# Scoring and softmax two units ahead in the first, rotary half of a fused attention and mixture-of-experts kernel

## What was changed

From step 2 on, step n of the rotary half scores unit n+2 in place of n+1, and its mask, exponential, inverse and normalising go with it. Step 2 does this for two units, 3 and 4, and step 30 for none; from step 31 on everything is one unit ahead as before. A third slot of probabilities, and of their maxima, sums and inverses, holds the unit in between. The query's projection runs three units ahead, with two of them in step 1. The pieces of keys move by a step, and so do the preparation of their weights. On VectorE, ScalarE and GpSimd the order within a step changes: both VectorE parts of the query's rotation come ahead of the last tile's mask, the last inverses come later, and GpSimd makes the low part of the query between the normalising of the first two tiles and that of the last two.

```diff
@@ -58,6 +58,7 @@
 
 
     XN_UNITS = (0, 1, 4, 5)
+    AHEAD = 2
 
     def chunks_of(n):
 
@@ -66,18 +67,44 @@
         if n == -1:
             return [("VT", 0), ("Qrope", 1), ("Vx", 0)]
         v, c1, found = n + 2, n // 4 + 1, []
-        if v < HALF:
+        if n < AHEAD:
             found.append(("Qrope", v))
-        elif v < UNITS:
+        elif v + 1 < HALF:
+            found.append(("Qrope", v + 1))
+        elif HALF <= v < UNITS:
             found += [("Q", v), ("K", v)]
         if c1 < HALF // 4:
-            if n % 4 < 3:
-                found.append([("Krope", c1), ("VT", c1), ("Vx", c1)][n % 4])
+            if n % 4 in (1, 2):
+                found.append([("VT", c1), ("Vx", c1)][n % 4 - 1])
+            if n == 0:
+                found.append(("Krope", 1))
+            if n % 4 == 3 and c1 + 1 < HALF // 4:
+                found.append(("Krope", c1 + 1))
             if n in XN_UNITS:
                 found.append(("XN", XN_UNITS.index(n)))
+            if n == AHEAD - 1:
+                found.append(("Qrope", v + 1))
         elif c1 < UNITS // 4:
             found.append(("V", c1, n % 4))
         return found
+
+    def query_of(n):
+
+        return [ch for ch in chunks_of(n) if ch[0] == "Qrope"][:1]
+
+    def second_query(n):
+
+        return [ch for ch in chunks_of(n) if ch[0] == "Qrope"][1:]
+
+    def behind_attend(n):
+
+        return [ch for ch in chunks_of(n) if ch[0] not in ("Qrope", "XN")]
+
+    def scored_in(n):
+
+        if n <= AHEAD or HALF - 1 <= n < UNITS - 1:
+            return n + 1
+        return n + 2 if n + 2 < HALF else None
 
     SHARED = NT // 2
     BLOCKS_MAX = (TOPK * B * S + E * (P - 1)) // P
...
@@ -178,9 +207,11 @@
             found.append(("O1", a))
 
 
-        if s == (3 if a + 1 <= HALF // GS else 4) and a + 1 < UNITS // GS:
+        if s == (2 if a + 1 < HALF // GS else 3 if a + 1 == HALF // GS else 4) and a + 1 < UNITS // GS:
             found.append(("KV", a + 1))
-        if 4 <= s < 8 and a + 1 < UNITS // GS:
+        if a + 1 < HALF // GS and 3 <= s < 7:
+            found.append((f"Q{s - 3}", a + 1))
+        elif a + 1 >= HALF // GS and 4 <= s < 8 and a + 1 < UNITS // GS:
             found += [(f"Q{q}", a + 1) for q in range(4) if s - 4 == (1 if (a, q) == (HALF // GS, 2) else q)]
         return found
...
@@ -272,11 +303,11 @@
 
 
         with ExitStack() as early:
-            accA_t, xrT_t, rope_t, t1_t, sw_t, vt_t, rows_t, bO_t = (
+            accA_t, xrT_t, rope_t, t1_t, sw_t, vt_t, rows_t, bO_t, p2_t = (
                 early.enter_context(nc.sbuf_tensor(name, [P, cols], dt)) for name, cols, dt in (
                     ("acc_a", NT * D, f32), ("xrT", 2 * KD * NT * P, f32r), ("rope", 2 * S, f32),
                     ("rope_sum", 3 * S, f32), ("rope_swapped", 2 * S, f32), ("vT", S, f32),
-                    ("const_rows", P, f32), ("b_o", D, f32)))
+                    ("const_rows", P, f32), ("b_o", D, f32), ("probs_third", P_COLS, f32)))
...
-        pr = p_t[:, :].rearrange("p (s c) -> p s c", s=2)
+        slot_of = lambda u: u % 3 if u < HALF else u % 2
+
+        def pr(u, first, last):
+
+            return (p2_t[:, first:last] if slot_of(u) == 2 else
+                    p_t[:, slot_of(u) * P_COLS + first:slot_of(u) * P_COLS + last])
+
         pT = pt_t[:, :].rearrange("p (h c) -> p h c", h=2)
         zT = z_t[:, :].rearrange("p (s h t) -> p s h t", s=4, h=2)
...
@@ -729,15 +766,19 @@
                         last.then_inc(wk_done, 1)
                 last.then_inc(w_done, 1)
 
+            def normalise_unit(u, it, tiles=range(TB)):
+
+                for i in tiles:
+                    until_apart(pool, r_done, TB * u + i + 1, it, TB * GS)
+                    piece = pr(u, P_OFF[i], P_OFF[i] + (i + 1) * P)
+                    pool.tensor_scalar(piece, piece, rinv[:, slot_of(u), i:i + 1], 1.0,
+                                       ALU.mult, ALU.mult).then_inc(p_norm, 1)
+
             def normalise(n, it, tiles=range(TB)):
-                if -1 <= n < UNITS - 1 and n not in ACT_NORMS:
-                    u = n + 1
-                    for i in tiles:
-
-                        until_apart(pool, r_done, TB * u + i + 1, it, TB * GS)
-                        piece = pr[:, u % 2, P_OFF[i]:P_OFF[i] + (i + 1) * P]
-                        pool.tensor_scalar(piece, piece, rinv[:, u % 2, i:i + 1], 1.0,
-                                           ALU.mult, ALU.mult).then_inc(p_norm, 1)
+
+                u = scored_in(n)
+                if u is not None and n < UNITS - 1 and n not in ACT_NORMS:
+                    normalise_unit(u, it, tiles)
 
             def scatter_rows(i):
...
@@ -854,8 +893,17 @@
                     for job in first_jobs:
                         weights(job, it)
                 weigh_choice(n)
-                if n >= 0:
-                    q_sin(n, it)
+                if AHEAD <= n < HALF - 2:
+                    q_sin(query_of(n), it)
+                    normalise(n, it, range(2))
+                    q_lo(second_query(n - 1), it)
+                    if n > AHEAD:
+                        q_lo(query_of(n), it)
+                    normalise(n, it, range(2, TB))
+                    if n == AHEAD:
+                        q_lo(query_of(n), it)
+                elif n >= 0:
+                    q_sin(query_of(n), it)
                     if landed:
                         scatter_y(landed[0], 1)
                     normalise(n, it, range(2))
...
@@ -877,10 +925,13 @@
                 for job in jobs_of(n)[1 if n == -2 else len(first_jobs):]:
                     if n == -2 and job[0] == "Q3":
                         pool.wait_ge(rope_in, 16)
-                        q_sin(n, it)
+                        q_sin(query_of(n), it)
                         first_powers(1)
-                        q_sin(n + 1, it)
+                        q_sin(query_of(n + 1), it)
                     weights(job, it)
+                q_sin(second_query(n), it)
+                if n == AHEAD:
+                    normalise_unit(n + 2, it)
                 send_rows(n, 1)
                 name_choice(n)
                 sum_choice(n)
...
@@ -1174,11 +1225,13 @@
                     return
                 nxt = n + 1 < UNITS
                 rotary = n + 2 < HALF
-                if rotary and n:
-                    project(chs[0], it)
-                if nxt:
-                    scores(n + 1, 0, it)
-                    scores(n + 1, 1, it)
+                u = scored_in(n) if nxt else None
+                if n:
+                    for ch in query_of(n):
+                        project(ch, it)
+                if u is not None:
+                    scores(u, 0, it)
+                    scores(u, 1, it)
                 if rotary:
...
@@ -1216,8 +1269,8 @@
                 if o_first and 2 <= n:
                     out_project(n, 0, it)
                 turn_probs(n, 2, it)
-                scores(n + 1, 2, it)
-                scores(n + 1, 3, it)
+                scores(u, 2, it)
+                scores(u, 3, it)
                 if not o_first and 2 <= n:
                     out_project(n, 0, it)
                 if 2 <= n:
@@ -1225,10 +1278,13 @@
                 if n == 0:
                     pe.wait_ge(x_lo, B * KD)
                 attend(n, it)
-                for ch in chs[1:2]:
+                for ch in second_query(n) + behind_attend(n):
                     project(ch, it)
                 turn_probs(n + 1, 0, it)
                 turn_probs(n + 1, 1, it)
+                if n == AHEAD:
+                    for i in range(TB):
+                        scores(n + 2, i, it)
 
             def last_unit():
...
@@ -1485,25 +1542,30 @@
                         kept(act, ("O", FINAL[SQUARED[n][0]]))
                         squares(SQUARED[n])
                     return
-                chunk_a(chs[0], it)
-                exp(n + 1, 0, it)
-                exp(n + 1, 1, it)
+                for ch in query_of(n):
+                    chunk_a(ch, it)
+                exp(u, 0, it)
+                exp(u, 1, it)
                 probs_hi(n, 2, it)
                 for ch in over_from(n):
                     chunk_a(ch, it)
                 for ch in behind(n, 1, "Krope"):
                     chunk_a(ch, it)
-                exp(n + 1, 2, it)
-                exp(n + 1, 3, it)
-                for ch in behind(n, 2, "Krope"):
+                exp(u, 2, it)
+                for ch in second_query(n - 1) + (query_of(n) if n > AHEAD else []):
                     chunk_b(ch, it)
-                chunk_b(chs[0], it)
+                exp(u, 3, it)
+                for ch in behind(n, 2, "Krope") + (query_of(n) if n <= AHEAD else []):
+                    chunk_b(ch, it)
                 z_part(n, it)
                 probs_hi(n + 1, 0, it)
                 probs_hi(n + 1, 1, it)
-                for ch in chs[1:2]:
+                for ch in second_query(n) + behind_attend(n):
```

(163 more changed lines are left out.)

16 lines of the change are left out of this document (8 added, 8 removed).

## The program it belongs to

```python
xn = _layernorm(x, axis=-1)
x = x + _L0_attn_ref(xn, ...) + _L0_ffn_ref(xn, ...)
# in _L0_ffn_ref
x = rmsnorm(hidden_states, ln1_w)
q = (x @ wq).reshape(B, S, HQ, D).transpose(0, 2, 1, 3)
k = (x @ wk).reshape(B, S, HKV, D).transpose(0, 2, 1, 3)
v = (x @ wv).reshape(B, S, HKV, D).transpose(0, 2, 1, 3)
q = q * cos + rotate_half(q) * sin
k = k * cos + rotate_half(k) * sin
k = jnp.repeat(k, HQ // HKV, axis=1)
v = jnp.repeat(v, HQ // HKV, axis=1)
scores = jnp.einsum('bhqd,bhkd->bhqk', q, k) / jnp.sqrt(jnp.float32(D))
scores = jnp.where(causal, scores, jnp.float32(-1000000000.0))
attn = jax.nn.softmax(scores, axis=-1)
o = jnp.einsum('bhqk,bhkd->bhqd', attn, v).transpose(0, 2, 1, 3).reshape(B, S, HQ * D)
x = resid + o @ wo
```

## Where the time went without the edit

| what | value |
|---|---|
| time, median of 3 runs | 747.94 us (747.59 to 749.06) |
| time of the profiled execution | 749.49 us |
| its span in the profile | 747.7 us |
| PE, matmul | 732.4 us busy (98%), 4700 instructions |
| PEld, weight load | 658.6 us (88%) |
| DVE, VectorE | 574.0 us (77%) |
| ACT, ScalarE | 513.7 us (69%) |
| POOL, GpSimd | 490.6 us (66%) |
| chain that ended last | PE 78%, DVE 8%, ACT 6%, POOL 3%, DMA 2%, issue 2% |

### One profiled run, no edit

The page is one execution under the profiler, slowest core; times in us unless marked ns, Lnnn a source line. Parts: engine busy times, 40 slices in busy tenths (PEclk is TensorE's granted clock), DMA queues, the critical chain, the costliest instruction groups (busy, mean ns, idle before and its releaser), DMA issues.

```text
span 747.7 us, 14683 instructions
## 1 busy us (share of the span) xinstructions
PE 732.4 (98%) x4700; PEld 658.6 (88%) x4700; DVE 574.0 (77%) x1732; ACT 513.7 (69%) x1274; POOL 490.6 (66%) x559
## 2 busy tenths in 40 slices
PE   7899999999999999999999999999999999999997
PEld 4678898888888898999888989999999999999996
DVE  7888979787888887776688666777777767777675
ACT  5777777777777876677446666666767666676762
POOL 6767778777767776436386755567565765666555
PEclk9999999999999999999999999999999999999999
DMA  6001000000111399000111444476977877677635
GB/s 200 23 1 36 15 22 15 21 19 19 43 30 29 120 321 271 16 15 16 43 29 46 130 151 137 111 168 145 229 180 174 184 175 164 143 153 168 149 36 168
DMA packets 102724, 76.99 MB, mean 103 GB/s; under 512 B 6950, under 2 KB 101498, under 8 KB 102650
## 3 DMA queue, kind: packets, MB, share of 16 engines
q1 hardware_dynamic: 91890, 63.41, 29.7%
q0 software_dynamic: 10608, 12.61, 10.4%
q10 hardware_dynamic: 152, 0.06, 0.0%
HBM read 51.36 MB, written 24.69 MB: 102 GB/s over the span
## 4 chain that ended last, share of the span: by engine, by line
PE 78%; DVE 8%; ACT 6%; POOL 3%; DMA 2%; issue 2%; ACTq 0%; DVEq 0%; POOLq 0%
PE j L947 22%; PE zb L947 12%; PE ob L947 11%; PE s L947 10%; PE t L1106 9%; POOL probs L739 3%; PE j L1051 3%; PE ob L1051 2%; DVE probs L1605 2%; DVE rope_sum L1652 2%; PE zb L1051 2%; ACT probs L1292 1%; PE s L1088 1%; DVE probsT L1620 1%; DMA moe_sum_dram<-late,slot_tokens 1%
## 5 line engine op out<-in xcount | busy, mean ns | idle before, releaser
L739 POOL TENSOR_SCALAR probs<-probs,inv_sum 128x256 f32<-128x256 f32 (+1 forms) x235 | 141.8, 616 | 139.1 <-DVE inv_sum L1611 127.6
L1292 ACT ACTIVATE probs<-probs,neg_max 128x128 f32<-128x128 f32 (+3 forms) x256 | 143.1, 559 | 100.9 <-DVE neg_max L1605 99.0
L947 PE MATMUL s<-k_heads,q_heads 128*128 128x256 f32 (+2 forms) x576 | 137.9, 360 | 1.2 <-DVE neg_max L1605 1.0
L1605 DVE CUSTOM_DVE_ANT_0 probs<-s,mask 128x128 f32<-128x128 f32 (+3 forms) x256 | 120.6, 485 | 15.9 <-PE s L947 10.1
L828 POOL DMA_INDIRECT moe_sum_dram<-late,slot_tokens x63 | 103.2, 1638 | 25.1 <-ACT late L1380 13.5
L1620 DVE TENSOR_TENSOR probsT<-t,probsT 128x384 fp32r<-128x384 f32 x191 | 100.8, 548 | 16.8 <-ACT probsT L1307 16.5
L1307 ACT ACTIVATE probsT<-t 128x384 fp32r<-128x384 f32 x191 | 90.1, 489 | 17.5 <-PE t L1106 17.3
L1106 PE MATMUL t<-ident,probs 128*128 128x128 f32 x638 | 94.4, 275 | 3.5 <-POOL probs L739 1.7
L947 PEld LDWEIGHTS s<-k_heads,q_heads 128*128 128x128 f32 x576 | 90.7, 190 | 6.0 <-DVE neg_max L1605 2.1
L1106 PEld LDWEIGHTS t<-ident,probs 128*128 128x128 f32 x638 | 72.9, 141 | 11.7 <-POOL probs L739 7.7
L947 PE MATMUL zb<-probsT,v_heads 128*128 128x512 f32 (+2 forms) x351 | 69.1, 341 | 1.4 <-DVE probsT L1620 0.6
(11 more groups left out here) (295 smaller groups left out, 1660.0 us busy)
## 6 DMA issues: line engine op xcount, KB each, us to landing
x_slots_dram<-mask SPq DMA_DIRECT2D x1, 8480.0 KB, 38.3
late<-x_slots_dram SPq DMA_DIRECT2D x32, 265.0 KB, 4.6
late<-in_L_ffn_weg_dram SPq DMA_DIRECT2D x63, 128.0 KB, 3.0
late<-in_L_ffn_weu_dram SPq DMA_DIRECT2D x63, 128.0 KB, 3.0
late<-in_L_ffn_wed_dram SPq DMA_DIRECT2D x63, 128.0 KB, 3.3
moe_sum_dram<-mask SPq DMA_DIRECT2D x2, 1152.0 KB, 7.0
raw_qk<-in_L_ffn_wq_dram SPq DMA_DIRECT2D x16, 128.0 KB, 2.3
raw_o<-in_L_ffn_wo_dram SPq DMA_DIRECT2D x8, 256.0 KB, 2.7
```

What stands on the lines that cost most here:

```text
L739: pool.tensor_scalar(piece, piece, rinv[:, u % 2, i:i + 1], 1.0, ALU.mult, ALU.mult).then_inc(p_norm, 1)
L947: m = pe.matmul(dst, lhs(a), rhs(b), start=first and i == 0, stop=last_ and i == 2, skip_group_check=skip)
L1292: act.activation(piece, piece, ACT.Exp, bias=nmax[:, u % 2, i:i + 1], scale=-1.0, accum_out=rsum[:, u % 2, i:i + 1]).then_inc(e_done, 1)
L1605: ve.tensor_tensor_reduce(pr[:, u % 2, P_OFF[i]:P_OFF[i] + width], bS[i % 2][:, 0:width], mask_t[:, S - width:S], INV_SCALE, BIG, ALU.add, ...
```

## Measured

The edit cost 0.52% of the run time.

The changed kernel took 752.59 us (median of 7 runs, 751.53 to 754.78) against 747.59 us of the kernel before (7 runs, 746.54 to 750.04). The ratio is 1.0052, with an interval of 1.0033 to 1.0071, so it is slower by half a per cent. The forecast was 744.9 us, faster.

A forecast was written before the change was run, and what follows sets the result against it. TensorE was taken to bound the rotary half, so only its waits could be given back. 5.5 us removed less 1.5 in step 2 and 1 of new waits made 3 us: 744.9 us, range 741.0 to 748.0.

The forecast's parts named there:

- TensorE sets the pace in the rotary half: Rotary half, 60 to 140 us: TensorE busy 79.2 of 80 us, VectorE 68.2, so only time in which TensorE waits can return.
- The waits for the normalised probabilities go: First turns of the next unit's probabilities, 20 to 340 us: of 7.5 us waiting for GpSimd's normalising, 5.5 us removed.
- 5.5 - 1 = 4.5 us net: The 1 is 1 us of new waits over 28 steps, for masks and the low part of the probabilities attend needs.
- The transition costs 1.5 us: Step 2: TensorE scores a second unit through two banks with nothing between the tiles and waits for masks, 1.5 us.
- Step 30 without scores costs nothing: Step 30, which scores no unit: no cost, since the work is only moved.
- The second half keeps the difference: Second half, bound by TensorE too: should keep the 3 us gained in the rotary half.
- The way named as the strongest to a slower end: 28 steps: VectorE awaits the sine product before the last mask; scoring or attend waits 0.25 us more each, about 751 us.

## Looking back

### Why the prediction was wrong

It forecast 744.9 us, 3 us faster, and the kernel with its scoring and softmax two units ahead came out 5.0 us slower (752.59 against 747.59 us, ratio 1.0052 with an interval of 1.0033 to 1.0071).

**The main cause** is the passage from one unit ahead to two, in steps 1 and 2. By the time that TensorE applies the probabilities of unit 4 to the values (its attend), the kernel was 7.8 us late, once the work that is merely done earlier is taken off; 0.5 us of that stood ahead of the first changed step, within the scatter of single executions. With two reorderings inside those two steps alone (the second query's products early in step 1, and the order of the kernel before in step 2), and all later steps as they were, the kernel took 748.25 us, ratio to the kernel before 0.9991 (0.9973 to 1.0010), so the slowdown was gone.

- **TensorE sets the pace in the rotary half, so only its waits can be given back: right.** It was busy 79.7 of 80 us between 100 and 180 us before and after.
- **The waits for the normalised probabilities go, counted at 5.5 us: right in kind.** Between 60 and 290 us the kernel before had 5.1 us of them on its weight loads, and the changed kernel none. From unit 4 to unit 28 the changed kernel gained 3.9 us in 24 steps, 0.16 us a step. New waits for masks (1.1 us from 100 to 260 us, where there were none) take a part. Forecast was 5.5 - 1 = 4.5 us net for the whole half, which is near.
- **The transition costs 1.5 us, in the masks of the doubled scores: here the sum failed.** This term was mis-sized: it measured 7.8 us (7.3 us from unit 1 on) in place of 1.5, because it counted the masks alone. Those were about what was forecast: 1.2 us of waiting, and 0.6 us for the key's low part, once the rest was out of the way. Three things were missed:
  - Step 1 projects three chunks where it had projected two, through two banks. The query projection that opens step 2 needs the bank of the second query, whose cosine product stood last in VectorE's order of step 1, and whose copy stood behind the probabilities' parts on ScalarE. TensorE waited 2.73 us. With both moved ahead the wait was gone, and attend of unit 31 came 3.9 us earlier; the timed runs did not show it clearly (ratio 1.0042, interval 1.0026 to 1.0058).
  - Step 2 is the last that scores one unit ahead, so its probabilities are turned at its own end. It was given the order made for two ahead, with inverses behind the last mask and the second query's low part between the tiles to normalise. TensorE waited 2.58 us. With the old order in that step it waited 0.2 us. The doubled scores then waited 1.8 us, and attend of unit 31 came 2.0 us earlier; no gain showed in the timed runs (ratio 1.0064).
  - Behind each of the two stalls the granted clock was 0.50 for 3.4 us, the lower of the two levels (1.2 in place of 2.4 GHz), up to 1.7 us of work each. With TensorE fed matmuls that nobody reads during the stalls the clock stayed at 1.00, and the kernel took 750.29 us, ratio 1.0015 (0.9998 to 1.0032), against 1.0052. The Trainium skill, page "TensorE: Matmul & The Clock Gate", Part 1, says that the throttled state is the default and that activity of the array releases it. By that rule filling a stall with such work keeps the rate, and this trace agrees (1.00 against 0.87 between 40 and 60 us).
- **Step 30 without scores costs nothing: no loss was found in it, but its neighbour was missed.** Step 29 has no query to project, so TensorE reaches the scores of unit 31 before the query's low part is there: it waits 0.5 us for it and 0.3 us for a mask, and 0.9 us is lost between units 28 and 31.
- **The second half keeps the difference: right.** The lag of 4.7 us at unit 31 is 4.6 us at unit 52.
- **The way named as the strongest to a slower end did not happen.** It had the steady steps lose 0.25 us each through VectorE's waiting for the sine product, for an end at about 751 us; they gained 0.16 us. That the time came out near that figure is chance: the slower end came from the two steps that were hardly looked at.

The sum as measured, up to unit 31: 7.8 us lost by unit 4, 3.9 won, 0.9 lost at the end, 4.7 us slower (rounded terms).

**What stays open.** With both reorderings 8 us were expected and 4.5 us came in the trace, as the passage still cost 3.4 us, about half of it by a half-clock stretch. The clocks of the timed runs (0.998 or above in eight of ten, 0.993 in the profiled one) suggest that most executions lack it. So a gain of the deeper pipeline over the kernel before is seen in its steady steps only, against one trace of that kernel, and not in the time of any kernel run here. And with step 2 alone in the old order attend of unit 31 came 2.0 us earlier while the time did not fall; four timed runs do not say why.

### What to carry to other kernels

A deeper pipeline has to be costed in three parts: what a steady step gains, what the one step costs in which the extra work is done, and what the drain costs. Go through the filling step engine by engine, with the bank that each product holds and the result that is still needed within that same step: an order that is right for the steady steps can be wrong there. Here 24 steps of 0.16 us could not pay for two stalls of 2.7 and 2.6 us, each with a stretch at half clock behind it.

### What the runs showed of the hardware

- Stalls of TensorE of 2.7 and 2.6 us each brought 3.4 us at a granted clock of 0.50. The first began 1.3 us behind the end of its stall, the second 0.4 us before the end of its own. A stall of the same size (2.8 us) did not bring one in the kernel that had lost the first stall: there the clock was 1.00 from 40 to 80 us. And with both stalls gone a stretch of 3.4 us came behind waits of 0.3, 0.6 and 1.2 us. So the length of a stall alone does not settle it.
- The run with TensorE kept busy gave 2.4 us back up to unit 31. The Trainium skill, page "TensorE: Matmul & The Clock Gate", Terms, gives the penalty as the throttled time times the share of the clock taken away; for the 6.8 us of two stretches that is, as an estimate, 3.4 us. The trace falls short of it. There TensorE still waited 0.6 us for the probabilities, and 1.2 us for a mask where the changed kernel waited 0.6 us; whether that is the whole difference was not tried.
- Such a stretch also lies near 355 to 360 us, in the second half, where TensorE is not idle for any wait that the profile shows. Just ahead of it TensorE ran 32 matmuls of only 32 columns each, and where the clock fell, it fell close to their end. In the kernel before, the projection behind them took 2.80 us; such a group takes 1.52 us at the full clock:

```profile
353.69 3.65 PE L1016 MATMUL j<-gate_cols,late 128*128 128x32 f32 x32
357.18 2.80 PE L947 MATMUL j<-xnT,w_qk 128*128 128x512 f32 x6
```

- That stretch was 3.4 us long in the kernels before and after, 6.8 us in two of the experiments and absent in the other two, with the same 32 matmuls in all of them. From attend of unit 35 to that of unit 36 it took 16.3, 17.9 and 14.7 us in turn, so a kernel's time can shift by 1.6 us either way here. Whether the earlier change or the single execution decides it is not shown.
